# Top-2 routing test of a cross-attention and FFN kernel: another algorithm, another place and other engines for it

### Which function is being tuned?

```python
# x: (32, 256, 256) fp32, ctx: (32, 77, 128) fp32
x = x + attention(layernorm(x), ctx, Wq, Wkv, Wo)      # 16 heads of 16
y = layernorm(x)
shared = square(relu(y @ Ws1)) @ Ws2
logits = y @ Wr                                        # 8 experts
top_vals, top_idx = top_k(logits, 2)
rw = softmax(top_vals)
prob = trunc(einsum(rw, one_hot(top_idx)))             # 1 only where a weight rounds to 1.0
routed = sum over e of prob[e] * (square(relu(y @ W1[e])) @ W2[e])
x = x + shared + routed
```

### What does the change do?

`gaps(0, 29)` leaves the last step of the schedule. For the first 56 tiles (28 batches) the largest and second largest of eight logits are found by maxima and minima of pairs: `rank_fours` (3 instructions, after `output_sums(d - 2)`) and `rank_twos` (7 instructions, after `y_moments(d)`) on DVE, and GpSimd then takes the difference and multiplies it by the row's scale. `gaps` is left for the last four batches (8 tiles), has one instruction more, and stands ahead of `output_sums(d - 1)`. Both halves' last sums stand ahead of `weights`, which has three instructions instead of five.

```diff
@@ gpsimd, after the last scale_y
+            n = slice(0, RANKED)                       # RANKED = 2 * (NB - 4)
+            pool.wait_ge(rank_step, 10)
+            nc.gpsimd.tensor_tensor(gap[:, n], second[:, n], first[:, n], ALU.subtract).then_inc(gap_step, 1)
+            pool.wait_ge(gap_step, 1)
+            nc.gpsimd.tensor_tensor(gap[:, n], gap[:, n], rsy[:, n], ALU.mult).then_inc(gap_step, 1)
@@ scalar
             def gap_exponentials():
-                act.wait_ge(top_step, 2 * 7)
+                act.wait_ge(gap_step, 2)
+                act.wait_ge(top_step, 8)
                 nc.scalar.activation(top[:, 3, :], top[:, 2, :], ACT.Exp).then_inc(gap_exp, 1)
@@ vector, gaps
                 link(nc.vector.tensor_tensor(gap[:, n], second[:, n], first[:, n], ALU.subtract))
+                link(nc.vector.scalar_tensor_tensor(gap[:, n], takes_all[:, n], 1.0, gap[:, n], ALU.is_equal, ALU.mult))
                 dve.wait_ge(scale2, 3 * b1)
                 link(nc.vector.tensor_tensor(gap[:, n], gap[:, n], rsy[:, n], ALU.mult))
@@ vector, new functions
+            lg, p8, q8 = logits[:, n_ranked, :], l2[:, n_ranked, :], prob[:, n_ranked, :]
+            def pairs(dst, a, b, op):
+                nc.vector.tensor_tensor(dst, a, b, op).then_inc(rank_step, 1)
+                rank_count[0] += 1
+            def level_done():
+                dve.wait_ge(rank_step, rank_count[0])
+            def rank_fours():
+                dve.wait_ge(logits_ready, NB - 4)
+                pairs(p8[:, :, 0:4], lg[:, :, 0:4], lg[:, :, 4:8], ALU.max)
+                pairs(p8[:, :, 4:8], lg[:, :, 0:4], lg[:, :, 4:8], ALU.min)
+                level_done()
+                pairs(q8[:, :, 4:6], p8[:, :, 4:6], p8[:, :, 6:8], ALU.max)
+            def rank_twos():
+                pairs(q8[:, :, 0:2], p8[:, :, 0:2], p8[:, :, 2:4], ALU.max)
+                pairs(q8[:, :, 2:4], p8[:, :, 0:2], p8[:, :, 2:4], ALU.min)
+                level_done()
+                pairs(p8[:, :, 0:2], q8[:, :, 2:4], q8[:, :, 4:6], ALU.max)
+                one = lambda t, c: t[:, :, c:c + 1].rearrange("p n c -> p (n c)")
+                pairs(first[:, n_ranked], one(q8, 0), one(q8, 1), ALU.max)
+                pairs(gap[:, n_ranked], one(q8, 0), one(q8, 1), ALU.min)
+                level_done()
+                pairs(second[:, n_ranked], one(p8, 0), one(p8, 1), ALU.max)
+                level_done()
+                pairs(second[:, n_ranked], second[:, n_ranked], gap[:, n_ranked], ALU.max)
@@ vector, weights
                 dve.wait_ge(gap_exp, 1)
                 link(nc.vector.tensor_scalar(second, e_gap, 1.0, None, ALU.add))
-                link(nc.vector.reciprocal(first, second))
-                link(nc.vector.tensor_scalar(gap, first, 1.0, None, ALU.is_ge))
-                link(nc.vector.scalar_tensor_tensor(first, many, 1.0, gap, ALU.is_equal, ALU.mult))
-                link(nc.vector.tensor_reduce(any1[:, :], first, AX.X, ALU.max))
+                link(nc.vector.tensor_scalar(takes_all, second, 1.0, None, ALU.is_le))
+                link(nc.vector.tensor_reduce(any1[:, :], takes_all, AX.X, ALU.max))
@@ vector, step (last step of the schedule)
-                if not m.exists:
-                    gaps(0, NB - 3)
@@ vector, after the schedule
             last_outputs(d)
             output_sums(d - 2)
+            rank_fours()
             last_residual(0)
             last_residual(1)
             last_statistics(d)
             y_moments(d)
+            rank_twos()
+            gaps(NB - 4, NB)
             output_sums(d - 1)
-            gaps(NB - 3, NB)
             last_sums(0)
+            last_sums(1)
             weights()
-            last_sums(1)
@@ tensor
-            pe.wait_ge(top_step, 2 * 7 + 5)
+            pe.wait_ge(top_step, 8 + 3)
```

More of the change, by code:

```diff
@@ L273, in build @@
         hT_half, hs_half, ffn_half = sem("hT_half"), sem("hs_half"), sem("ffn_half")
+        rank_step, gap_step = sem("rank_step"), sem("gap_step")
         top_step, gap_exp, any_done, flag_ready = sem("top_step"), sem("gap_exp"), sem("any_done"), sem("flag_ready")
@@ L293, in build @@
         out_t = out_d.rearrange("(n j p) d -> p n j d", p=P, j=2)
+        first, second, gap, e_gap, takes_all = (top[:, n, :] for n in range(5))
+        RANKED = 2 * (NB - 4)
         block = ctx.enter_context(nc.Block())
@@ L999, in link @@
                 dve.wait_ge(top_step, len(links))
-            first, second, gap, e_gap, many = (top[:, n, :] for n in range(5))
             wide = lambda t: t.unsqueeze(2).to_broadcast([P, t.shape[-1], NE])
@@ L1009, in gaps @@
                 link(nc.vector.tensor_tensor(prob[:, n, :], logits[:, n, :], wide(first[:, n]), ALU.is_ge))
-                link(nc.vector.tensor_reduce(many[:, n], prob[:, n, :], AX.X, ALU.add))
+                link(nc.vector.tensor_reduce(takes_all[:, n], prob[:, n, :], AX.X, ALU.add))
                 link(nc.vector.scalar_tensor_tensor(l2[:, n, :], prob[:, n, :], -BIG, logits[:, n, :], ALU.mult, ALU.add))
@@ L1013, in gaps @@
                 link(nc.vector.tensor_tensor(gap[:, n], second[:, n], first[:, n], ALU.subtract))
+                link(nc.vector.scalar_tensor_tensor(gap[:, n], takes_all[:, n], 1.0, gap[:, n], ALU.is_equal, ALU.mult))
                 dve.wait_ge(scale2, 3 * b1)
                 link(nc.vector.tensor_tensor(gap[:, n], gap[:, n], rsy[:, n], ALU.mult))
+            n_ranked = slice(0, RANKED)
+            lg, p8, q8 = logits[:, n_ranked, :], l2[:, n_ranked, :], prob[:, n_ranked, :]
+            rank_count = [0]
+            def pairs(dst, a, b, op):
[21 more added lines that the diff above has]
+                pairs(second[:, n_ranked], second[:, n_ranked], gap[:, n_ranked], ALU.max)
             def weights():
@@ L1269, in _ @@
                 dve.wait_ge(y_half, 2)
-                nc.vector.tensor_tensor(prob[:, :, :], prob[:, :, :], wide(first), ALU.mult).then_inc(top_step, 1)
-                dve.wait_ge(top_step, 2 * 7 + 6)
+                nc.vector.tensor_tensor(prob[:, :, :], logits[:, :, :], wide(first), ALU.is_ge).then_inc(top_step, 1)
+                dve.wait_ge(top_step, 8 + 4)
+                nc.vector.tensor_tensor(prob[:, :, :], prob[:, :, :], wide(takes_all), ALU.mult).then_inc(top_step, 1)
+                dve.wait_ge(top_step, 8 + 5)
                 dve.sem_inc(g_added, 1)
```

### What did one profiled run look like?

How to read it: one execution, slowest core, us unless ns; L and a number is a source line. 1 busy time by engine, 2 the same in 40 slices (tenths; PEclk the granted TensorE clock), 3 DMA queues, 4 the chain that set the end, 5 groups by cost and what they waited for, 6 DMA issues and landing times.

```text
span 413.3 us, 12292 instructions
## 1 busy us (share of the span) xinstructions
PE 392.5 (95%) x4236; PEld 334.7 (81%) x4236; DVE 373.3 (90%) x882; ACT 327.0 (79%) x674; POOL 261.1 (63%) x397
## 2 busy tenths in 40 slices
PE   8797999999999999999999999999999999998683
PEld 4465788988998888888888888888888888887472
DVE  5769899999999999999999999999999999998764
ACT  2358888888888889888888888888888888888731
POOL 5476888888886477767666666676866665542310
PEclk9799999999999999999999999999999999999989
DMA  8756778777799888888987787877788866653001
GB/s 269 218 121 170 187 188 211 185 174 159 179 217 205 155 201 199 201 189 193 215 202 181 175 208 175 196 196 183 203 205 184 197 161 153 164 137 92 28 27 52
DMA packets 141023, 71.85 MB, mean 174 GB/s; under 512 B 43520, under 2 KB 137696, under 8 KB 140960
## 3 DMA queue, kind: packets, MB, share of 16 engines
q1 hardware_dynamic: 139664, 69.37, 70.3%
q10 hardware_dynamic: 1296, 1.68, 1.2%
HBM read 43.30 MB, written 24.83 MB: 165 GB/s over the span
## 4 chain that ended last, share of the span: by engine, by line
PE 87%; DVE 6%; ACT 2%; DMA 2%; issue 1%; SPq 0%; DVEq 0%; ACTq 0%
PE M L1391 21%; PE M L1403 13%; PE psO L1350 12%; PE psS L1331 9%; PE psA L1362 8%; PE M L1382 7%; PE M L1439 7%; PE psA L1375 2%; DMA zw<-in_z 2%; PE M L1433 2%; PE psA L1376 2%; PE psA L1369 2%; PE psO L1297 1%; DVE pl L1060 1%; DVE nm L1069 1%
## 5 line engine op out<-in xcount | busy, mean ns | idle before, releaser
L690 ACT ACTIVATE ph<-psS,sscale 128x512 f16<-128x512 f32 x192 | 124.5, 649 | 19.8 <-PE psO L1350 17.0
L1060 DVE TENSOR_TENSOR pl<-psS,ph 128x512 f16<-128x512 f32 x192 | 120.6, 640 | 16.6 <-ACT psS L692 13.3
L692 ACT ACTIVATE psS<-psS,sscale 128x512 f32<-128x512 f32 x192 | 118.9, 619 | 0.0
L1069 DVE TENSOR_REDUCE nm<-psA 128x8 f32<-128x616 f32 x126 | 99.1, 786 | 3.6 <-PE psA L1362 3.3
L590 POOL TENSOR_TENSOR kbd<-kth,headmask 128x616 f16<-128x616 f16 x64 | 76.6, 1219 | 3.2 <-ACT kth L677 3.2
L1350 PE MATMUL psO<-vh,ph 128*128 128x34 f16 (+1 forms) x704 | 73.5, 178 | 1.5 <-DVE pl L1060 1.5
L1350 PE MATMUL psO<-vh,pl 128*128 128x34 f16 (+1 forms) x704 | 72.7, 177 | 0.0
L1350 PE MATMUL psO<-vl,ph 128*128 128x34 f16 (+1 forms) x704 | 72.6, 177 | 0.0
L1350 PEld LDWEIGHTS psO<-vh,ph 128*128 128x128 f16 x704 | 60.6, 96 | 9.2 <-DVE pl L1060 2.4
L1331 PE MATMUL psS<-qst,kst 128*128 128x256 f16 x352 | 64.1, 271 | 3.5 <-DVE pl L1060 3.5
L1403 PE MATMUL M<-xnT,wq 128*128 128x256 f32 x256 | 60.7, 380 | 0.7 <-ACT wq L749 0.4
(11 more groups left out here) (151 smaller groups left out, 751.4 us busy)
## 6 DMA issues: line engine op xcount, KB each, us to landing
qst<-qt_scratch SPq DMA_DIRECT2D x32, 288.0 KB, 3.8
X<-in_x SPq DMA_DIRECT2D x32, 256.0 KB, 4.4
qt_scratch<-qh SPq DMA_DIRECT2D x64, 128.0 KB, 3.8
out<-ost SPq DMA_DIRECT2D x31, 256.0 KB, 3.7
qst<-qt_scratch SPq DMA_DIRECT2D x32, 240.0 KB, 4.7
xT<-in_xt SPq DMA_DIRECT2D x21, 256.0 KB, 4.7
qt_scratch<-ql SPq DMA_DIRECT2D x32, 128.0 KB, 4.2
zc<-in_zz SPq DMA_DIRECT2D x32, 90.0 KB, 4.0
```

Source lines behind the costliest of these rows:

```text
L690: nc.scalar.activation(ph[:, e, 0:n, :], src, ACT.Exp, scale=sscale[:, 0:1])
L692: nc.scalar.activation(src, src, ACT.Exp, scale=sscale[:, 0:1]).then_inc(ph_ready, 1)
L1060: nc.vector.tensor_tensor(pl[:, e, 0:n, :], psS[e][:, 0:n * S].rearrange("p (n q) -> p n q", n=n), ph[:, e, 0:n, :], ALU.subtract).then_in ...
L1069: nc.vector.tensor_reduce(nm[:, t, 8 * h:8 * h + 8].rearrange("p (g h) -> p g h", g=2), src, AX.X, ALU.max, negate=True).then_inc(max_read ...
```

### How long did it take before?

| what | before |
|---|---|
| median of 3 runs (lowest to highest) | 413.27 us (412.06 to 414.86) |
| profiled execution: its own time, its span | 415.13 us, 413.3 us |
| busy: PE, DVE, ACT, POOL | 95%, 90%, 79%, 63% |
| chain that ended last, by engine | PE 87%, DVE 6%, ACT 2% |
| mean granted clock of PE over the span | 0.985 |
| granted clock, 388.0 to 393.3 us | 1.00 |
| granted clock, 393.3 to 400.5 us | 0.76 |
| granted clock, 400.5 to 406.6 us | 1.00 |
| DVE busy, 388.0 to 393.3 us | 5.06 of 5.30 us |
| DVE busy, 400.5 to 406.6 us | 2.54 of 6.10 us |

### Faster or slower?

New time over old: 0.9885, so faster.

| what | before | after |
|---|---|---|
| median of 4 runs on one chip (lowest to highest) | 412.79 us (412.06 to 414.86) | 408.86 us (405.33 to 409.51) |
| ratio of the times, 95% interval | | 0.9885 (0.9847 to 0.9923) |
| profiled execution: its time, its span | 415.13 us, 413.3 us | 409.51 us, 407.7 us |
| start of the last step's attention product (`M<-wo,onT`) | 388.82 us | 388.97 us |
| from there to the end of the span | 24.48 us | 18.73 us |

The account below looks back on a forecast made before the run. TensorE was taken to bound the kernel until the schedule's last step. Stall 2.5 + clock 0.4 + order of the end 2.1 - stores 0.4 = 4.6 us gained, so 408.7 us, range 407.2 to 410.8.

Parts of the forecast that it names:

- The sum: Whole kernel: the forecast gains and losses together make it 4.6 us faster, 408.7 us.
- The stall: Last step: TensorE stands still 2.48 us while VectorE's test delays the low part; removing it gains about 2.5 us.
- the order of the end: Kernel's end: last sum directly follows the other sums, ending near 408.5 instead of 410.6 us, a gain of 2.1 us.
- the clock: After TensorE's idle time in the last step: granted clock 0.76, partly recovered without that idle time, counted as 0.4 us.
- The pairs in the idle stretches: Last step, VectorE: `rank_fours` delays the last residual by 0.2 us; `rank_twos` and `gaps` overrun their idle time by some 0.6.
- The slow way that the forecast feared: Last step: strided pairs take twice their size, late residual starves TensorE, its clock falls for 6 us of products; 414.5 us.
- GpSimd's two instructions: Last step, GpSimd: both were claimed to end before the exponential needs them; no time counted.
- The stores' term: Kernel's end: three stores now follow closely on each other, which takes 0.4 us off the gain.
- the factors: Kernel's end: the factor instructions fall behind the last sum, under the last store; no separate time counted.

### Why was the prediction right in its sum, and where its terms were off?

**The main cause.** Two things made the kernel faster, and both were measured apart. First, the routing test of 58 tiles no longer stands on VectorE between the output sums and the low part (`pl`) that TensorE's last score product waits for: that product starts 2.64 us earlier (1.83 us behind the start of the attention product instead of 4.47). With only this test left out the last stretch (from the start of the attention product to the end) took 20.69 us instead of 23.36 and the kernel 410.9 us against 414.5. Second, the last output sum no longer stands behind the small test, the first half's sum and the five factor instructions (`weights`), which came one after another behind the other sums: it ends 7.74 us behind the first residual of the last batch instead of 10.13, of which the stores give back 0.41. With only this order changed the last stretch was 2.19 us shorter and the kernel took 412.37 us against 414.5. 2.64 + 2.39 - 0.41 = 4.6 us; the medians fell by 3.9 us, with an interval of 3.2 to 6.3 us worked out from the ratio (0.9847 to 0.9923 of 412.79), and by 4.7 us when both kernels were timed again (413.99 to 409.33). Measured apart, the two changes shorten the last stretch by 2.67 and 2.19 us, 4.9 together. Most of what the changed kernel lacks of that is its small test, which now covers eight tiles and not six: its last sum ends 7.74 us behind the first residual, against 7.46 with the order alone changed.

**The sum, forecast 4.6 us.** It was met, in part by luck. The stall brought 0.14 us more than forecast and the order of the end 0.29 us more, and together they made up for the 0.4 us counted for the clock, which bring nothing where the clock does not fall.

**The stall, forecast 2.5 us.** Right. The forecast was that TensorE's idle time ahead of the last score product goes. It was 2.48 us, and the product came 2.64 us earlier, because VectorE's low part now ends before TensorE is free: the product even starts 0.16 us before the attention product ahead of it counts as done.

**The clock, forecast 0.4 us.** This step was mis-sized. The forecast said that the stall has a second price, a low clock behind it (0.76 between 393.3 and 400.5 us of the only trace it had), and counted a part of it. A second execution of the kernel before had the same idle stretch and a clock of 1.00 behind it: 6.03 us from the score product to the residual instead of 7.18, which is what the changed kernel takes (6.02). So the term is either 1.15 us or nothing. In three traces with the idle stretch the clock fell behind it in two; in four without it (the changed kernel twice, the test left out, the plain test moved) it never fell until the last batch's products were done. That is suggestive but too few to call shown. The clock also fell elsewhere, where this stall has no part: early in the first trace of the kernel before (15.8 to 22.4 us), in the middle of the trace with only the order of the end changed (135.0 to 138.3 us), and, with TensorE given unneeded products in the stall, about 388.5 to 391.9 us, just ahead of the filled stretch. So that last trace, in which the clock stood at 1.00 through and behind the stretch, does not show that the filling kept it up. It brought no time either (ratio 1.0006, interval 0.9963 to 1.0049, which allows a gain of up to 1.5 us). How often the clock falls stays open. The Trainium skill, "TensorE: Matmul & The Clock Gate", section "What's actually happening", says that the gate knows only two levels and that the monitor's window runs freely, not from the kernel's start, so that the point at which the clock changes varies. The trace agrees with the levels (1.00 in the idle stretch itself, 0.50 for 2.00 us afterwards); that the clock fell behind the same stall in one execution of the same kernel and not in another fits the second statement, which no run here can prove.

**The pairs in the idle stretches, forecast to delay the last batch's first residual by 0.2 us and the output sums by 0.6 more.** "The pairs" are the ten maxima and minima that replace the test of the first 56 tiles. The first delay did not come; the second came out as 0.77 us, for another reason than the forecast had. The three instructions ahead of the residual took 0.99 us (the forecast had 1.1 us, a little more than its own three sizes add up to) and ended 0.03 us before it; the residual came 7.85 us behind the attention product, exactly as with the first test left out. The seven others ended 0.43 us before the last logits were there, so they cost nothing. What delayed the output sums by 0.77 us (6.08 instead of 5.31 behind the residual) is that the last eight tiles' test waits for those logits and now runs ahead of the sums, 1.85 us long. The slow way that the forecast feared (strided pairs at twice the size, a late residual, a low clock in the last products) did not come either: the two largest pairs took 0.68 us together, the residual was on time, and the clock was 1.00 until the last batch's products were done (403.5 us). GpSimd's two instructions ended 1.6 us before the exponential started, as forecast.

**What the pairs are worth.** With the plain test put into the same idle stretch in their place, the test of 56 tiles took 3.96 us in one piece, the output sums started 1.95 us later, and the end came 1.96 us later. So the place alone is not enough: the pairs' 2.6 us, cut in two, fit where the plain test in one piece does not. A plain test cut in two was not tried. The Trainium skill, "VectorE: DVE Perf Modes", section "The TRN2 errata — SBUF-src ops pay a fixed extra latency per instruction", has an fp32 tensor_tensor add at (N + 151) cycles of 0.96 GHz, by which an estimate is 0.62 us for 448 elements and 0.17 for 8; the trace agrees with 0.62 and 0.17. A test whose instructions all read every logit pays the long form five times, the pairs halve the elements from level to level.

**The order of the end, forecast a gain of 2.1 us less 0.4 for the stores.** Measured 2.39 and 0.41. The forecast had the whole delay of the output sums right (0.8 us, measured 0.77) but by its own numbers left 1.9 us for the four sums, which took 1.66. The stores' term came out as forecast: the kernel ended 3.14 us behind the last sum instead of 2.73. The last three stores are now issued one behind the other within 1.4 us, and the two small ones took 2.1 us from issue to landing instead of 1.7. The forecast put the factors under the last store, so that reading the flag would not become the new end; that held in the changed kernel by 0.8 us. It is not to be taken for granted: with the five factor instructions of before behind the sums TensorE was done with the flag only 0.1 us ahead of the last store's wait. The factors took 1.5 us there and 0.7 us in the changed kernel, so the two instructions saved give this order its slack.

### What carries over to other kernels?

Small work of no urgency belongs into an idle stretch of its engine that the timeline shows, cut into pieces that fit; look at what the next instruction in the program's order feeds, since 3.8 us of it in the wrong place held TensorE back by 2.64 us. When the last store ends the kernel, put every write ahead of bookkeeping, and then check which chain becomes the next end. Count from a common point close to the change when the traces of whole runs scatter by more than the change is worth, and take two traces before a clock seen in one of them goes into a sum.

### What did the runs show of the hardware that was not expected?

TensorE's clock fell late and not always. In the first trace of the kernel before it was at 1.00 through 2.47 us without any product, fell within the first 1.53 us of renewed work, and stood at 0.50 (the 1.2 GHz level) for the next 2.00 us, in which TensorE was busy for 1.79 us. The second trace had the same idle stretch and stayed at 1.00. Two fp32 transposes took 0.66 us at the lower level and 0.41 at the full one. In the trace with only the order of the end changed it also fell behind a wait for a load in the middle of the kernel, again at 1.00 in the wait and at 0.50 behind it (columns: stretch, its length, busy time of PE, PEld, DVE, ACT and POOL with counts, PEclk, DMA share, GB/s):

```profile
132.40:134.70 2.30, 0.00 (x0) 0.02 (x1) 1.27 (x7) 0.25 (x1) 2.00 (x4) 1.00 0.47 53
135.00:138.30 3.30, 3.30 (x11) 2.60 (x10) 2.09 (x3) 2.40 (x4) 0.60 (x2) 0.50 0.72 180
```

It fell without a long wait, too: in the kernel that gives TensorE unneeded products during the stall it fell at about 388.5 us, ahead of these products. From 385.0 us to there TensorE was busy for 1.86 us, and none of its waits was longer than 0.8 us. The same stretch of the schedule in the first trace of the kernel before (382.75 to 386.25 us, TensorE busy for the same 1.86 us) brought no fall.

The start of the last step differed by over 4 us between executions (387.71 to 392.37 us) though the work ahead of it is nearly the same in all kernels. Two things are part of that scatter. TensorE's score products waited between none and 3.3 us for the loads of the score maxima between 100 and 215 us; why those loads are late in some executions was not tried. And the two latest starts (392.21 and 392.37 us) are in the traces that have both the longest of these waits (2.8 and 3.3 us) and a stretch of low clock ahead of that start (from 135.0 and from about 388.5 us): 3.3 us at half the clock cost an estimated 1.6 us each.
